# A fused conv-gate and mixture-of-experts kernel: stages in a new order, and the dispatch table broadcast from SBUF rows

## Chip, cores and metric

One Trainium2 chip, all 8 cores. Each core runs the same program on 4 of the 32 images and no core waits for another. The time is device microseconds of the slowest core.

## The reference

For each image (16x16 pixels, 64 channels), all in float32:

```
n = layernorm over channels(x)                       # eps 1e-6
A = covariance of n over the pixels, divided by its trace
y = mean of the rows of sqrt(trace) * NewtonSchulz5(A)     # 64x64 matrix square root
y = relu(conv1(y)); g = sigmoid(conv2(y))            # the input is 1x1, so each conv is one 64x64 product
x = x + g * n
t = layernorm over channels(x)                       # tokens = pixels, eps 1e-5
d = softmax(t @ gate_w + gate_b), top 2 of 16 experts, renormalised
out = x + sum over e of d[e] * ((silu(t @ w1[e]) * (t @ w2[e])) @ w3[e])
```

Every expert is computed for every token; `d` is zero for the 14 experts that a token doesn't use.

## The kernel before

The 4 images of a core are two pairs, numbered 0 and 1; a pair is one tile of 128 partitions by 4 tokens by 64 channels (512 tokens). Each engine has its own program and they meet by semaphores. The order of the first part is written out by hand: `stage_order` sorts the names in `PLACES` by a place for each pair, and each engine walks through that list and does what it has for a stage. Pair 0 runs ahead of pair 1 by some 20 places. The stages are statistics, aggregate, inverse (a power on GpSimd), centre, normalise, transposes, covariance, the Newton steps (`SQUARE_T`, `NEXT_W`, `NEXT_T`), `POOLED`, `CONV1`, `CONV2`, `TANH`, `GATED`, `RESIDUAL`, the token layer norm (`TOKEN_...`), `TOKENS` (transposes of the normalised tokens, L678), `LOGITS` (L690), `TOP`, `PLACES`, `SHARE`, `FIRST` and `WEIGHTS`. Pair 1 goes through this list up to `RESIDUAL`; its token stages are in `LATE`, a table of the step of the expert loop in which they are done. `warm` (L697) issues matmuls whose result nobody reads, so many after the stages named in `WARM_AFTER`.

The expert loop has 16 steps, 8 for each pair, two experts in a step. `expand` (L720) makes both hidden halves of each expert with 512-column matmuls, ScalarE takes the Silu (L379), VectorE the product `hidden` (L537), `project` (L732) multiplies by w3 into a bank where expert 2k takes partitions 0 to 63 and expert 2k+1 the others, VectorE weighs it by the dispatch table (`weigh`, L550), and GpSimd adds it to the sum (L312, L315). VectorE does `hidden` of step n, then late stages, then the weighing of step n-2 (from step 9 on n-1), all in order. `project(n)` waits until step n-2 is weighed. At the end TensorE transposes the sums back (`untranspose_last`, L752), VectorE adds the residual (L565), and SyncE stores.

The dispatch table `disp` holds for each pair and expert a row of 512 weights, the same in 64 partitions. It is made so: GpSimd makes `dtok` (tokens in partitions), TensorE transposes it in step 1 for pair 0 and in step 7 for pair 1 (`AT_DISPATCH`, L707), ScalarE copies the result to `dT` (64 partitions, one for each expert and token block, L370), SyncE writes `dT` to DRAM (L260), waits for it, and issues six broadcasts from DRAM into `disp` (L265), in the parts of `DISPATCH_PARTS`: step 0 of the pair, steps 1 and 2, steps 3 to 7, each for the two halves of the partitions. A row of 512 weights is 2 KB; a pair's table is 2 MB as it lies in `disp`.

```
sp.wait_ge(dispatch_out[q], 16)
for own, arrived in zip(DISPATCH_PARTS[q], disp_in[q]):
    for e in range(2):
        sp.dma_start(disp[halves[e], q, own, :], dispatch_v[e, q, own, :].partition_broadcast(HALF)).then_inc(arrived[e], 16)
```

Of the kernel before, what the change touches and what calls it, by code (L numbers as in the profile page):

```python
# [14 lines left out]
F32 = mybir.dt.float32  # L15
# [8 lines left out]
P = 128  # L24
# [12 lines left out]
DISPATCH_PARTS = ((slice(0, 1), slice(1, 3), slice(3, EP)),) * PAIRS  # L37
# [6 lines left out]
PLACES = {"STATS": (0, 16), "AGGREGATE": (6, 31), "INVERSE": (13, 37), "CENTRE": (13, 41), "NORMALISE": (22, 46), "TRANSPOSE": (29, 53),  # L44
          "ROW_SUM": (27, 51), "SQUARES": (28, 52), "ROW": (34, 58), "KEEP_X": (35, 60), "ROW_TERMS": (36, 63), "KEEP_ROW": (40, 64),
          "TRACE": (50, 77), "COVARIANCE": (41, 65), "INVERSE_TRACE": (55, 83), "ROOT": (62, 91), "FIRST_T": (58, 85), "KEEP_A": (61, 88),
# [4 lines left out]
          "W_VECTOR": (122, 144), "SQUARE_LAST_T": (119, 142), "KEEP_LAST_SQUARE": (123, 146), "KEEP_W_VECTOR": (126, 149),  # L51
          "T_VECTOR": (129, 152), "KEEP_T_VECTOR": (134, 157), "POOLED": (138, 160), "KEEP_POOLED": (143, 188), "CONV1": (147, 191),
          "RELU": (152, 196), "CONV2": (156, 201), "TANH": (161, 205), "GATED": (163, 209), "RESIDUAL": (168, 222), "TOKEN_STATS": (172,),
          "TOKEN_AGGREGATE": (178,), "TOKEN_INVERSE": (185,), "TOKEN_CENTRE": (185,), "TOKEN_NORMALISE": (194,), "TOKENS": (212,), "KEEP_TOKENS_LEFT": (218,), "KEEP_TOKENS_RIGHT": (218,), "LOGITS": (224,), "KEEP_LOGITS": (233,),
          "TOP": (238,), "PLACES": (243,), "SHARE": (248,), "FIRST": (251,), "WEIGHTS": (256,)}

LATE = {"TOKEN_STATS": 0, "TOKEN_AGGREGATE": 0, "TOKEN_INVERSE": 0, "TOKEN_CENTRE": 1, "TOKEN_NORMALISE": 1,
        "TOKENS": 3, "KEEP_TOKENS_LEFT": 3, "KEEP_TOKENS_RIGHT": 3, "LOGITS": 4, "KEEP_LOGITS": 4, "TOP": 4, "PLACES": 5, "SHARE": 5,
        "FIRST": 5, "WEIGHTS": 3}

WARM_AFTER = {("POOLED", 1): 6, ("CONV1", 1): 1, ("TOKENS", 0): 2}
# [4 lines left out]
def stage_order():  # L66

    order = [(at, c, n, name) for n, (name, places) in enumerate(PLACES.items()) for c, at in enumerate(places)]
    return [(name, c) for _, c, _, name in sorted(order)]


def build(nc, x, conv_w1, conv_b1, conv_w2, conv_b2, gate_w, gate_b, ffn_w1, ffn_w2, ffn_w3, out):
    x_v = x.rearrange("b h w c -> (b h w c)").rearrange("(n p f) -> p n f", p=P, f=J * C)
    out_v = out.rearrange("b h w c -> (b h w c)").rearrange("(n p f) -> p n f", p=P, f=J * C)

    dispatch = nc.dram_tensor("dispatch", (PAIRS, E, J, P), F32, kind="Internal").ap()
    dispatch_v = dispatch.rearrange("n (k two) j p -> two n k (j p)", two=2)

    with ExitStack() as ctx:
# [3 lines left out]
        def sem(name):  # L83
# [10 lines left out]
        gw = sb("gw", [C, E])  # L94
# [53 lines left out]
        dT = sb("dT", [E * J, PAIRS, P])  # L148
# [17 lines left out]
            sem("ident_zeroed"), sem("ident_ready"), sem("consts"), sem("eye_made"), sem("eyes_made"), sem("table_loaded"))  # L166
        stats_made, moments_made, spread_made, rstd_made, normalised = (
# [27 lines left out]
        dispatch_out = [sem(f"dispatch_out{q}") for q in range(PAIRS)]  # L195
        disp_in = [[[sem(f"disp_in{q}_{i}_{e}") for e in range(2)] for i in range(len(DISPATCH_PARTS[q]))] for q in range(PAIRS)]
# [8 lines left out]
        parts = [slice(i * W_EXPERTS, (i + 1) * W_EXPERTS) for i in range(W_PARTS)]  # L205

# [35 lines left out]
        def _(sp):  # L242
# [11 lines left out]
            sp.dma_start(gw[:, :], gate_w).then_inc(gw_in, 16)  # L254
# [18 lines left out]
        def _(pool):  # L273
# [9 lines left out]
            def stage_of(stage, c):  # L283
                if stage == "INVERSE":
                    pool.wait_ge(consts, 2 + E)
                    pool.wait_ge(spread_made, c + 1)
                    for i in range(2):
                        own = slice(i * J // 2, (i + 1) * J // 2)
                        nc.gpsimd.tensor_tensor(rstd[:, c, own], spread[:, c, own], minus_half[:, own], ALU.pow).then_inc(rstd_made, 1)  # L289
# [3 lines left out]
                elif stage == "TOKEN_INVERSE":  # L293
                    pool.wait_ge(token_spread_made, c + 1)
                    for i in range(2):
                        own = slice(i * J // 2, (i + 1) * J // 2)
                        nc.gpsimd.tensor_tensor(rstd[:, c, own], spread[:, c, own], minus_half[:, own], ALU.pow).then_inc(token_rstd_made, 1)  # L297
# [28 lines left out]
        def _(act):  # L326
            def stage_of(stage, c):
# [4 lines left out]
                elif stage == "KEEP_X":  # L332
                    act.wait_ge(xn_T, c + 1)
# [60 lines left out]
        def _(dve):  # L394
            nc.vector.memset(ones[:], 1.0).then_inc(eyes_made, 1)
            nc.vector.memset(cT[:, :, 0, 0:1], 1.0).then_inc(eyes_made, 1)
# [9 lines left out]
            def row_statistics(c, done):  # L406
                for j in range(J):
# [3 lines left out]
            def aggregate(c, ready, done, spread_done, eps):  # L411
                dve.wait_ge(ready, c + 1)
                for j in range(J):
                    last = nc.vector.bn_aggr(moments[:, c, j, :], stats[:, c, j, :])
                last.then_inc(done, 1)
                dve.wait_ge(done, c + 1)
                nc.vector.tensor_scalar(spread[:, c, :], moments[:, c, :, 1], eps, None, ALU.add).then_inc(spread_done, 1)  # L417
# [390 lines left out]
```

## Time and profile before

| | us |
|---|---|
| median of 3 runs | 91.29 (91.03 to 91.77) |
| the profiled execution, its own time | 91.09 |
| its span on the slowest core (core 0) | 89.3 |
| spans of all cores | 83.9 to 89.3 |

The profile is of one execution. Its page shows the slowest core; the trace has all cores. Busy time of an engine is the sum over its instructions; the chain that ended last is followed back from the last instruction, at each step to what released it. The clock in the profile is the share of TensorE's clock that was granted; it doesn't tell the two levels (1.2 and 2.4 GHz) apart, which are seen in the duration of equal matmuls. A DMA engine's busy share is the time that its packets took, and can come out a little above 1.

### The profile page before, as it was taken

How to read it: one execution, taken by the hardware profiler on the slowest of the kernel's cores; microseconds unless marked ns; L12 is line 12 of the kernel's file. 1: busy time of each engine (PE TensorE's matmuls, PEld its weight loads, DVE VectorE, ACT ScalarE, POOL GpSimd, SP SyncE). 2: the span in 40 equal slices, each digit the busy share in tenths (PEclk: the TensorE clock that was granted, in tenths of full speed). 3: DMA queues.
4: the chain of work that ended last, by engine and by line, in shares of the span. 5: the costliest groups of instructions: out<-in, count | busy, mean ns of one | idle time of the engine just before them, and what ended most of it. 6: DMA issues, size and time to landing. Idle time of an engine off the chain costs nothing.

```text
span 89.3 us, 1413 instructions; the slowest of 8 cores (83.9 to 89.3 us)
## 1 busy us (share of the span) xinstructions
PE 78.8 (88%) x444; PEld 39.8 (45%) x444; DVE 54.2 (61%) x187; ACT 28.3 (32%) x72; POOL 25.0 (28%) x52
## 2 busy tenths in 40 slices
PE   0059999999999999997599998999999999999980
PEld 0026577899788832321354532233233323322580
DVE  4677544519413566960846799457866853867850
ACT  6033614320120026255033343433543352255000
POOL 5156220000600030600005238613642355055000
PEclk9999999999999999999999999999999999999998
DMA  1449890000000000016399600004898940000011
GB/s 43 96 133 202 174 197 17 7 0 0 0 0 0 0 0 0 22 52 181 117 245 218 130 0 0 4 15 129 212 117 173 227 93 0 0 0 0 0 59 59
DMA packets 7711, 6.52 MB, mean 73 GB/s; under 512 B 2968, under 2 KB 5656, under 8 KB 7704
## 3 DMA queue, kind: packets, MB, share of 16 engines
q1 hardware_dynamic: 7704, 6.44, 32.8%
q8 instruction: 3, 0.05, 0.3%
q14 instruction: 4, 0.03, 0.2%
HBM read 6.11 MB, written 0.33 MB: 72 GB/s over the span
## 4 chain that ended last, share of the span: by engine, by line
PE 75%; DMA 10%; DVE 7%; issue 2%; ACT 2%; POOL 1%; SPq 1%; DVEq 0%; POOLq 0%
PE bank L720 29%; PE bank L732 15%; PE bank L590 8%; PE bank L697 5%; DMA disp<-dispatch 4%; PE bank L678 3%; DMA dispatch<-dT 3%; PE bank L690 3%; PE bank L752 3%; DMA xs<-in_x 2%; PE bank L599 2%; DVE t_buf L550 1%; PE bank L613 1%; PE bank L603 1%; PE bank L606 1%
## 5 line engine op out<-in xcount | busy, mean ns | idle before, releaser
L720 PE MATMUL bank<-xst,w 64*128 64x512 f32 x128 | 34.8, 653 | 0.0
L537 DVE TENSOR_TENSOR g_buf<-s_buf,bank 128x512 f32<-128x512 f32 x32 | 21.8, 686 | 12.3 <-ACT s_buf L379 12.1
L379 ACT ACTIVATE s_buf<-bank 128x512 f32<-128x512 f32 x32 | 19.1, 598 | 28.0 <-PE bank L720 28.0
L720 PEld LDWEIGHTS bank<-xst,w 64*128 64x128 f32 x128 | 13.1, 198 | 17.0 <-DVE g_buf L537 12.9
L732 PE MATMUL bank<-g_buf,w 128*64 128x512 f32 x64 | 17.3, 617 | 2.0 <-DVE t_buf L550 2.0
L315 POOL TENSOR_TENSOR acc<-acc,t_buf 128x512 f32<-128x512 f32 x10 | 12.7, 1271 | 14.7 <-DVE t_buf L550 14.3
L550 DVE TENSOR_TENSOR t_buf<-bank,disp 128x512 f32<-128x512 f32 x16 | 10.9, 684 | 2.8 <-DMA disp<-dispatch 2.3
L732 PEld LDWEIGHTS bank<-g_buf,w 128*64 128x64 f32 x64 | 3.2, 134 | 13.5 <-issue 13.4
L599 PE MATMUL bank<-ident,xn 128*128 128x128 f32 x4 | 1.7, 464 | 5.6 <-DVE xn L426 5.5
L297 POOL TENSOR_TENSOR rstd<-spread,minus_half 128x2 f32<-128x2 f32 x4 | 2.8, 721 | 12.2 <-DVE spread L417 12.2
L312 POOL TENSOR_TENSOR acc<-t_buf 128x512 f32<-128x512 f32 x2 | 2.5, 1274 | 12.2 <-DVE t_buf L550 12.2
L697 PE MATMUL bank<-ident 128*128 128x128 f32 x18 | 4.9, 448 | 0.0
L697 PEld LDWEIGHTS bank<-ident 128*128 128x128 f32 x18 | 4.1, 326 | 0.4 <-issue 0.3
L590 PE MATMUL bank<-cT 64*64 64x65 f32 (+1 forms) x32 | 3.8, 333 | 0.3 <-DVE cT L463 0.2
L303 POOL TENSOR_TENSOR first<-first,shares 128x64 f32<-128x64 f32 x4 | 1.1, 293 | 9.9 <-DVE shares L528 9.9
L289 POOL TENSOR_TENSOR rstd<-spread,minus_half 128x2 f32<-128x2 f32 x4 | 2.8, 709 | 3.6 <-DVE spread L417 3.6
L599 PEld LDWEIGHTS bank<-ident,xn 128*128 128x128 f32 x4 | 0.9, 230 | 6.0 <-issue 5.5
L469 DVE SCALAR_TENSOR_TENSOR cT<-bank,eye 128x64 f32<-128x64 f32 x6 | 1.3, 224 | 3.5 <-PE bank L590 3.5
L690 PEld LDWEIGHTS bank<-gw,xst 64*128 64x128 f32 x16 | 2.7, 256 | 1.0 <-issue 1.0
L678 PE MATMUL bank<-ident,tn 128*64 128x128 f32 x32 | 3.0, 350 | 0.0
L690 PE MATMUL bank<-gw,xst 64*128 64x16 f32 x16 | 2.9, 318 | 0.0
L590 PEld LDWEIGHTS bank<-cT 64*64 64x64 f32 x32 | 2.3, 203 | 1.3 <-DVE cT L463 0.8
(104 smaller groups left out, 72.2 us busy)
## 6 DMA issues: line engine op xcount, KB each, us to landing
disp<-dispatch SPq DMA_DIRECT2D x4, 640.0 KB, 9.8
w<-in_L_ffn_w SPq DMA_DIRECT2D x4, 256.0 KB, 5.0
disp<-dispatch SPq DMA_DIRECT2D x4, 256.0 KB, 5.0
w<-in_L_ffn_w SPq DMA_DIRECT2D x1, 512.0 KB, 5.4
disp<-dispatch SPq DMA_DIRECT2D x4, 128.0 KB, 3.6
xs<-in_x SPq DMA_DIRECT2D x2, 128.0 KB, 2.4
out<-o_buf SPq DMA_DIRECT2D x2, 128.0 KB, 1.7
cw<-in_L_conv_w SPq DMA_DIRECT2D x4, 16.0 KB, 3.0
```

The lines of the kernel that those rows point to most:

```text
L289: nc.gpsimd.tensor_tensor(rstd[:, c, own], spread[:, c, own], minus_half[:, own], ALU.pow).then_inc(rstd_made, 1)
L315: nc.gpsimd.tensor_tensor(acc[:, q, :], acc[:, q, :], t_buf[:, n % T_BUFS, :], ALU.add).then_inc(accumulated, 1)
L379: nc.scalar.activation(s_buf[:, e, :], ps_h1[e][:, :], ACT.Silu).then_inc(silu_done, 1)
L537: nc.vector.tensor_tensor(g_buf[:, n % 2, e, :], s_buf[:, e, :], ps_h2[e][:, :], ALU.mult).then_inc(hidden_made, 1)
L550: nc.vector.tensor_tensor(t_buf[:, n % T_BUFS, :], ps_y[n % 2][:, :], disp[:, q, k, :], ALU.mult).then_inc(weighed, 1)
L590: last = nc.tensor.matmul(to[image, :], left[image, :], right[image, :], start=start, stop=stop)
L599: last = nc.tensor.transpose(act_matrix(c, h * P, P), xn[:, c, h * P:(h + 1) * P], ident[:])
L678: last = nc.tensor.matmul(tokens_psum(c, j)[part, :], tn[:, c, j, :], ident[:], start=True, stop=True)
L690: last = nc.tensor.matmul(logits_psum(j % 2)[:, j // 2, :], xst[0:C, c, j * P:(j + 1) * P], gw[:], start=True, stop=True)
L697: nc.tensor.matmul(bank[3][:, 0:P], ident[:], ident[:], start=True, stop=True)
L720: nc.tensor.matmul(to[e][:, :], w12[rows, i, :], xst[rows, q, :], start=True, stop=True).then_inc(made, 1)
L732: last = nc.tensor.matmul(ps_y[n % 2][part, :], w3[:, 2 * (n % EP) + e, :], g_buf[:, n % 2, e, :], start=True, stop=True)
```

## The change

The order becomes an explicit list `ORDER` of stage and pair. Statistics, aggregate, inverse, centre, normalise, transposes, and likewise gate, residual and the token layer norm are split in two halves of the tokens, each with its own semaphore count, and ordered singly. Pair 1's Newton stages stand later against pair 0's than before; pair 0's gate, residual and token layer norm stand between them. `CONV2`, `TANH`, `GATED` and `RESIDUAL` of pair 1 move into the expert loop (`LATE`). The biases of the two convolutions become stages of their own. Warming matmuls stand singly between pair 1's stages and one in step 0. The logits' weights are padded with zeros from 16 to 128 columns, so the logits fill one bank. The two shares are made on ScalarE instead of VectorE. The second expert of step 0 waits for the logits to be read.

The dispatch table's transpose is made in four parts, so that `dT` has one partition for each expert, with all 512 weights of a pair. The DRAM tensor is gone. For each pair SyncE issues 16 DMAs, one for each expert, each from one partition's row to 64 partitions; the weighing of a step waits for the two rows of that step.

```diff
-PLACES = {"STATS": (0, 16), "AGGREGATE": (6, 31), "INVERSE": (13, 37), "CENTRE": (13, 41), "NORMALISE": (22, 46), "TRANSPOSE": (29, 53),
...
-WARM_AFTER = {("POOLED", 1): 6, ("CONV1", 1): 1, ("TOKENS", 0): 2}
+ORDER = """
...
+    CONV2_BIAS.0 KEEP_POOLED.0 KEEP_VECTOR1.1 CONV1.0 RELU.0 NEXT_W1.1 CONV2.0 TANH.0 NEXT_T1.1 KEEP_W1.1 GATED0.0
+    RESIDUAL0.0 GATED1.0 TOKEN_STATS0.0 RESIDUAL1.0 SQUARE_T2.1 WARM.1 KEEP_SQUARE2.1 KEEP_VECTOR2.1 NEXT_W2.1 WARM.1
+    A_VECTOR.1 KEEP_A_VECTOR.1 NEXT_T2.1 KEEP_W2.1 SQUARE_LAST_T.1 WARM.1 W_VECTOR.1 WARM.1 TOKEN_AGGREGATE0.0
+    TOKEN_INVERSE0.0 KEEP_LAST_SQUARE.1 TOKEN_STATS1.0 KEEP_W_VECTOR.1 TOKEN_AGGREGATE1.0 TOKEN_INVERSE1.0 T_VECTOR.1
+    WARM.1 TOKEN_CENTRE0.0 KEEP_T_VECTOR.1 POOLED.1 TOKEN_CENTRE1.0 TOKEN_NORMALISE0.0 KEEP_POOLED.1 TOKENS0.0
+    TOKEN_NORMALISE1.0 TOKENS1.0 KEEP_TOKENS_LEFT.0 KEEP_TOKENS_RIGHT.0 CONV1_BIAS.1 CONV1.1 CONV2_BIAS.1 RELU.1 WARM.1
+    LOGITS.0 KEEP_LOGITS.0 TOP.0 PLACES.0 SHARE.0 FIRST.0 WEIGHTS.0
+""".split()
+
+LATE = {"CONV2": 0, "TANH": 0, "GATED0": 0, "RESIDUAL0": 0, "GATED1": 0, "RESIDUAL1": 0, "TOKEN_STATS0": 1, "TOKEN_AGGREGATE0": 1, "TOKEN_STATS1": 1,
+        "TOKEN_AGGREGATE1": 1, "TOKEN_INVERSE0": 0, "TOKEN_INVERSE1": 0, "TOKEN_CENTRE0": 2, "TOKEN_CENTRE1": 2, "TOKEN_NORMALISE0": 2,
+        "TOKEN_NORMALISE1": 2, "TOKENS0": 3, "TOKENS1": 3, "KEEP_TOKENS_LEFT": 3, "KEEP_TOKENS_RIGHT": 3, "LOGITS": 4, "KEEP_LOGITS": 4,
+        "TOP": 4, "PLACES": 5, "SHARE": 5, "FIRST": 5, "WEIGHTS": 3}
...
-        gw = sb("gw", [C, E])
+        gw = sb("gw", [C, P])
...
-        dT = sb("dT", [E * J, PAIRS, P])
+        dT = sb("dT", [E, PAIRS, TOK])
...
-        disp_in = [[[sem(f"disp_in{q}_{i}_{e}") for e in range(2)] for i in range(len(DISPATCH_PARTS[q]))] for q in range(PAIRS)]
+        disp_in = [[sem(f"disp_in{q}_{k}") for k in range(EP)] for q in range(PAIRS)]
...
-        def logits_psum(h):
-            return bank[6 + h][:, 0:J // 2 * E].rearrange("p (j e) -> p j e", e=E)
-
-        dispatch_psum = bank[6][0:E * J, 0:P]
+        def logits_psum(c):
+            return bank[(3, 7)[c]][:, :].rearrange("p (j e) -> p j e", e=P)
+
+        dispatch_psum = bank[6][0:E, 0:TOK]
...
                 sp.wait_ge(dT_kept, q + 1)
-                sp.dma_start(dispatch[q].rearrange("e j p -> (e j) p"), dT[:, q, :]).then_inc(dispatch_out[q], 16)
-
-                sp.wait_ge(dispatch_out[q], 16)
-                for own, arrived in zip(DISPATCH_PARTS[q], disp_in[q]):
+                for k in range(EP):
                     for e in range(2):
-                        sp.dma_start(disp[halves[e], q, own, :], dispatch_v[e, q, own, :].partition_broadcast(HALF)).then_inc(arrived[e], 16)
+                        row = dT[2 * k + e:2 * k + e + 1, q, :]
+                        sp.dma_start(disp[halves[e], q, k, :], row.unsqueeze(1).broadcast_to([1, HALF, TOK])).then_inc(disp_in[q][k], 16)
...
+                    act.wait_ge(share_tanh_made, c + 1)
+                    for i, sign in enumerate((1, -1)):
+                        nc.scalar.activation(shares[:, c, i, :], share_tanh[:, c, :], ACT.Copy, bias=0.5, scale=0.5 * sign).then_inc(share_made, 1)
...
+            nc.vector.memset(gw[:, E:P], 0.0).then_inc(gw_padded, 1)
...
-                for own, arrived in zip(DISPATCH_PARTS[q], disp_in[q]):
-                    if k == own.start:
-                        for e in range(2):
-                            dve.wait_ge(arrived[e], 16)
+                dve.wait_ge(disp_in[q][k], 2 * 16)
                 dve.wait_ge(y_made, n + 1)
...
-                        last = nc.tensor.matmul(logits_psum(j % 2)[:, j // 2, :], xst[0:C, c, j * P:(j + 1) * P], gw[:], start=True, stop=True)
+                        last = nc.tensor.matmul(logits_psum(c)[:, j, :], xst[0:C, c, j * P:(j + 1) * P], gw[:], start=True, stop=True)
...
-                nc.tensor.transpose(dispatch_psum, dtok[:, q, :, :].rearrange("p e j -> p (e j)"), ident[:]).then_inc(dispatch_T, 1)
+                for j in range(J):
+                    last = nc.tensor.transpose(dispatch_psum[:, j * P:(j + 1) * P], dtok[:, q, :, j], ident[:])
+                last.then_inc(dispatch_T, 1)
...
+                    elif e:
+                        pe.wait_ge(logits_kept, 1)
```

## Rows read from the trace of the kernel before

**Rows 1.** The page: busy time of each engine, and the chain by engine.

```profile
PE 78.8 (88%) x444; PEld 39.8 (45%) x444; DVE 54.2 (61%) x187; ACT 28.3 (32%) x72; POOL 25.0 (28%) x52
...
PE 75%; DMA 10%; DVE 7%; issue 2%; ACT 2%; POOL 1%; SPq 1%; DVEq 0%; POOLq 0%
```

**Rows 2.** Span and granted clock by core.

```profile
core 0: 89.3 us, clock 0.996
...
core 3: 83.9 us, clock 1.000
```

**Rows 3.** Chain of core 0 in order of time: start us, us, what.

```profile
24.98 1.90 PE bank L678 x16
...
29.64 5.00 PE bank L720 x10
...
35.44 2.74 DMA dispatch<-dT
...
38.71 3.80 DMA disp<-dispatch
...
60.76 1.01 PE bank L732 x4
61.77 1.92 PE bank L720 x8
```

**Rows 4.** The same chain of core 3.

```profile
23.77 0.26 PE bank L666 x4
24.03 0.26 PE bank L590 x4
24.29 1.02 PE bank L678 x16
25.31 0.64 PE bank L697 x4
...
30.97 0.23 PE bank L707
```

**Rows 5.** Timeline of core 0: start, us, engine, line, what, idle before it.

```profile
2.86 0.60 DVE L408 BATCH_NORM_STATS2 stats<-xs 128x6 f32<-128x64 f32 x4 [0.72 <-DMA xs<-in_x]
...
22.38 1.46 POOL L297 TENSOR_TENSOR rstd<-spread,minus_half 128x2 f32<-128x2 f32 x2 [9.28 <-DVE spread L417]
...
34.56 0.30 PE L707 MATMUL bank<-ident,dtok 128*64 128x128 f32 x1
34.66 0.60 ACT L379 ACTIVATE s_buf<-bank 128x512 f32<-128x512 f32 x1 [0.57 <-PE bank L720]
...
35.16 0.26 ACT L370 ACTIVATE dT<-bank 64x128 f32<-64x128 f32 x1
...
42.59 0.69 DVE L550 TENSOR_TENSOR t_buf<-bank,disp 128x512 f32<-128x512 f32 x1 [2.32 <-DMA disp<-dispatch]
...
43.42 1.08 PE L732 MATMUL bank<-g_buf,w 128*64 128x512 f32 x4 [1.58 <-DVE t_buf L550]
...
84.49 0.69 DVE L550 TENSOR_TENSOR t_buf<-bank,disp 128x512 f32<-128x512 f32 x1 [0.37 <-PE bank L732]
```

**Rows 6.** Timeline of SyncE's queue on core 0.

```profile
38.20 3.73 SPq L265 DMA_DIRECT2D disp<-dispatch  x6
...
84.14 3.31 SPq L268 DMA_DIRECT2D out<-o_buf  x2
```

**Rows 7.** Stretch of core 0: busy us, granted clock, DMA share, GB/s last.

```profile
48.00:50.00 2.00, 2.00 (x15) 1.67 (x15) 1.20 (x7) 0.00 (x0) 0.02 (x1) 1.00 1.07 215
```

**Rows 8.** The same view of core 1, half a microsecond.

```profile
42.00:42.50 0.50, 0.50 (x6) 0.21 (x4) 0.46 (x2) 0.04 (x1) 0.00 (x0) 1.00 0.45 180
```

**Rows 9.** DMA of core 0: issues by line, then landing times of the table.

```profile
disp<-dispatch SPq DMA_DIRECT2D x4, 128.0 KB, 3.6
dispatch<-dT SPq DMA_DIRECT2D x2, 32.0 KB, 2.3
...
DMA to landing us min/median/max: 2.8/5.0/11.4
```

More of the change, by code:

```diff
@@ L205, in build @@
         parts = [slice(i * W_EXPERTS, (i + 1) * W_EXPERTS) for i in range(W_PARTS)]
+        blocks = [slice(h * J // 2, (h + 1) * J // 2) for h in range(2)]
         def by_token(t, c):
@@ L283, in stage_of @@
             def stage_of(stage, c):
-                if stage == "INVERSE":
+                if stage[:-1] == "INVERSE":
+                    h = int(stage[-1])
+                    own = blocks[h]
                     pool.wait_ge(consts, 2 + E)
[L286 to L289, printed above, removed]
+                    pool.wait_ge(spread_made, 2 * c + h + 1)
+                    nc.gpsimd.tensor_tensor(rstd[:, c, own], spread[:, c, own], minus_half[:, own], ALU.pow).then_inc(rstd_made, 1)
                 elif stage == "ROOT":
@@ L292, in stage_of @@
                     nc.gpsimd.tensor_tensor(root[:, c:c + 1], variance[:, c:c + 1], half[:], ALU.pow).then_inc(root_made, 1)
[L293 to L297, printed above, removed]
+                elif stage[:-1] == "TOKEN_INVERSE":
+                    h = int(stage[-1])
+                    own = blocks[h]
+                    pool.wait_ge(token_spread_made, 2 * c + h + 1)
+                    nc.gpsimd.tensor_tensor(rstd[:, c, own], spread[:, c, own], minus_half[:, own], ALU.pow).then_inc(token_rstd_made, 1)
                 elif stage == "WEIGHTS":
@@ L506, in stage_of @@
                     dve.wait_ge(logits_made, c + 1)
-                    for h in range(2):
-                        last = nc.vector.tensor_tensor(lg[:, c, h:J:2, :], logits_psum(h), gb[:].unsqueeze(1).broadcast_to([P, J // 2, E]), ALU.add)
-                    last.then_inc(logits_kept, 1)
+                    nc.vector.tensor_tensor(lg[:, c], logits_psum(c)[:, :, 0:E], gb[:].unsqueeze(1).broadcast_to([P, J, E]), ALU.add).then_inc(logits_kept, 1)
                 elif stage == "TOP":
@@ L525, in stage_of @@
                                                 places[:, c, :, i].unsqueeze(2).broadcast_to([P, J, E]), ALU.is_equal).then_inc(first_found, 1)
-                    dve.wait_ge(share_tanh_made, c + 1)
-                    for i, sign in enumerate((1, -1)):
-                        nc.vector.tensor_scalar(shares[:, c, i, :], share_tanh[:, c, :], 0.5 * sign, 0.5, ALU.mult, ALU.add).then_inc(share_made, 1)
             def hidden(n, e):
@@ L595, in stage_of @@
                 one = slice(c, c + 1)
-                if stage == "TRANSPOSE":
-                    for h in range(2):
-                        pe.wait_ge(normalised, 2 * c + h + 1)
-                        last = nc.tensor.transpose(act_matrix(c, h * P, P), xn[:, c, h * P:(h + 1) * P], ident[:])
-                    last.then_inc(xn_T, 1)
+                if stage[:-1] == "TRANSPOSE":
+                    pe.wait_ge(normalised, 2 * c + k + 1)
+                    nc.tensor.transpose(act_matrix(c, k * P, P), xn[:, c, k * P:(k + 1) * P], ident[:]).then_inc(xn_T, 1)
                 elif stage == "ROW":
@@ L649, in stage_of @@
                     per_image(dve_vector(c, AT_POOL), cT[:, c, NEWTON, 1:1 + C], t_vec[:, one]).then_inc(pool_made, 1)
+                elif stage == "CONV1_BIAS":
+                    pe.wait_ge(cb1_in, 16)
+                    pe.wait_ge(vec15_made, c + 1)
+                    for image in halves:
+                        first_row = slice(image.start, image.start + 1)
+                        nc.tensor.matmul(act_vector(c, AT_CONV1)[image, :], cb1[first_row, :], ones[first_row, 0:1], start=True, stop=False)
                 elif stage == "CONV1":
@@ L652, in stage_of @@
                         pe.wait_ge(cw1_in[h], 16)
-                    pe.wait_ge(cb1_in, 16)
-                    for image in halves:
-                        first_row = slice(image.start, image.start + 1)
-                        nc.tensor.matmul(act_vector(c, AT_CONV1)[image, :], cb1[first_row, :], ones[first_row, 0:1], start=True, stop=False)
                     pe.wait_ge(pooled_kept, c + 1)
                     per_image(act_vector(c, AT_CONV1), cw1, pooled[:, one], start=False).then_inc(conv1_made, 1)
-                elif stage == "CONV2":
-                    for h in range(2):
-                        pe.wait_ge(cw2_in[h], 16)
+                elif stage == "CONV2_BIAS":
                     pe.wait_ge(cb2_in, 16)
```

141 lines of the change are left out of this document (71 added, 70 removed), and 4 rows, old and new, of the table PLACES.

## The prediction

> **What bounds the kernel now.** I read the page first: TensorE is busy 88% of the span of the slowest core, and the chain of work that ended last is 75% TensorE and 10% DMA [rows 1]. So the kernel is bound by matmuls, with one place where DMA sets the pace. Second, the spans by core: core 0 takes 89.3 us and core 3 takes 83.9 us for the same program [rows 2]; what separates them is worth finding. Third, the chains of both cores in order of time. On core 0 the sixteen token transposes take 1.90 us and the first ten expanding matmuls 5.00 us, 500 ns each; on core 3 the same sixteen transposes take 1.02 us, and in the steady loop eight expanding matmuls take 1.92 us, 240 ns each [rows 3, 4]. The granted clock is 1.00 throughout, and the factor of two is that of TensorE's two levels, 1.2 and 2.4 GHz: core 0 runs slow from the warming matmuls to about 34.6 us, core 3 doesn't. Fourth, the one DMA wait: core 0 copies the transposed table to SBUF by 35.4 us, writes it to DRAM (2.74 us), reads it back (3.80 us), and the first weighing starts at 42.59 us after VectorE has idled 2.32 us [rows 3, 5]. TensorE loses 1.58 us by it [rows 5]. From there on a step costs 1.92 + 1.01 = 2.93 us of matmuls [rows 3], sixteen times, and the table's rows are there in time.
>
> The profiled execution took 91.09 us, 1.79 us more than its span; the median of the runs is 91.29 us. I add 1.79 us to every span below.
>
> **The change, conv and layer-norm part.** Removed from the path ahead of the first expanding matmul: the second pair's last convolution (0.26 us of bias matmuls and 0.26 us for the rest on core 3) and three of the four warming matmuls behind the token transposes, 0.64 us for four, so 0.48 us [rows 4]. Gated product, residual, statistics, centring and normalising of pair 0 now go in halves, so the second half's work covers the first half's wait for GpSimd; two powers took 1.46 us there in a row [rows 5], and the transposes can start behind one of them, 0.7 us earlier. Sum on a core at the fast level: 0.26 + 0.26 + 0.48 + 0.7 = 1.7 us. Between nothing (VectorE now alternates with pair 1's Newton steps, and the half not hidden comes back) and about 3 us (the whole chain of pair 0 also starts earlier, since it is put ahead of pair 1's) I take 1.7. What moved into step 0 (second pair's convolution, gate, residual) lies under that step's matmuls and the waits for Silu; if that cover were gone it would cost the 0.5 us named above once.
>
> Denser warming: six single warming matmuls are put between pair 1's Newton products, which on cores 0, 1, 2 and 4 could keep the fast level. Core 0 reached its dispatch transpose at 34.56 us, core 3 at 30.97 us [rows 4, 5], so this is worth up to 3.6 us on the slowest core and nothing on core 3.
>
> Wide logits: 128 columns instead of 16, eight matmuls. The trace has the same weights (64x128) with 128 columns in the token transposes, 1.02 us for sixteen [rows 4]; so eight cost at most about 0.5 us of columns behind weight loads that the narrow ones need as well. I cost it at nothing, bound 0.5 us. Moving the shares from VectorE to ScalarE, four transposes instead of one (0.23 us [rows 4] each at most, narrower here) and a copy of 16x512 instead of 64x128 (0.60 us as the other 512-column copies, against 0.26 us [rows 5]) together put the table's readiness 0.6 us later, on a path that gains more than that. The added zeroing of 64x112 for the wide weights ends long before VectorE's first statistics, ahead of which it waits 0.72 us for the input [rows 5], so it is free; uncovered it would cost some 0.1 us.
>
> So core 3 would transpose at 30.97 - 1.7 = 29.3 us; the transpose to the end of the copy took 35.42 - 34.56 = 0.86 us [rows 5], now 0.6 us more, and the first table DMA is issued at about 30.8 us.
>
> **The change, table part.** Removed: one 32 KB DMA to DRAM, 2.74 us with its landing, and six broadcasts. Added: sixteen DMAs for each of two pairs, each reading one row of 2 KB in a single SBUF partition 64 times. Issue first: six took 3.73 us on the queue of SyncE, 0.62 us each [rows 6]; two per step are 1.24 us against 2.93 us of matmuls, and sixteen are 9.9 us. Nothing urgent is queued behind them on SyncE: the first output store is due at 84 us. This part alone is hidden.
>
> Then the reading. All 16 DMA engines now ask one partition for the same row. The trace of before has no such transfer; all its sources are DRAM or 64 and more partitions. The bounds are far apart. Optimistic: the row is as quick to read as the DRAM rows that are now read 64 times, 215 GB/s with the engines 1.07 busy [rows 7]; 131072 bytes take 0.61 us. Pessimistic: the row gets only what one engine gets when all sixteen are busy, 215 / (16 x 1.07) = 12.6 GB/s, 10.4 us. Between them: the memory side of one partition is as wide as one engine, and gives what an engine moves when nothing is in its way. The quickest stretch that I find is core 1 at 42.0 us, 180 GB/s with the engines 0.45 busy: 180 / (16 x 0.45) = 25.0 GB/s [rows 8], or 5.24 us a row. I take this one. A transfer's source so far was spread over 64 partitions or more or over DRAM, and sixteen engines drew on it at once; with one partition as the source that spread is gone, and a single requester's width is the row nearest to a single source, between ends that are 17 times apart. The Trainium skill says as much, more strongly: SBUF — State Buffer, section "Door 1: The DMA port swizzle", puts partitions 0 to 3 (with 32 to 35) on one port with an asymptote of 27.2 GB/s. By that figure a row costs 4.82 us, 32 rows 154 us and the whole 194 us; no run here shows it yet.
>
> Each step needs two rows, 10.5 us, against 2.93 us of matmuls: DMA becomes the bound. VectorE stands in the weighing of step k, behind it the hidden product of the next step, behind that TensorE and GpSimd. Pair 1's rows are issued in step 7, behind the weighing of step 3, when eight rows of pair 0 are still queued, so the 32 rows run without a gap. Sum: first issue 30.8; latency 2.2 us (the quickest 128 KB broadcast landed in 2.8 us [rows 9] less 0.61 of its own); 32 x 5.24 = 167.8; last weighing to the end 89.3 - 84.49 = 4.8 us [rows 5]; that is a span of 205.6 us. TensorE idles most of each step and I expect the slow level, as core 0 shows it behind a stretch with gaps, so the last sums cost some 0.9 us more. With 1.8 us around the span: 208 us. The conv part's gain is in the first term only, and is 1 to 3% of this.
>
> **The rivals.**
> 1. The row is read at the rate of DRAM rows, and everything is faster. For it: engines seem to be the limit in the DRAM case (busy share 1.07), and nothing in the trace forbids it. Against it: one partition instead of a memory with many channels. Time: core 3's span 83.9 less 1.7 gives 82.2, plus 1.8 is 84 us; the 2.32 us wait of core 0 is gone, as a first row lands at 30.8 + 0.6 + 3.6 = 35 us [rows 9] and the third step's matmuls come later. If the warming doesn't hold the fast level on some core, its share of 3.6 us stays and it is 86 to 87 us. It is decided by one number: at t us a row the span is 37.8 + 32 t, and reaches 89.3 us only at t = 1.6 us, 81 GB/s; below 1.47 us (half of 2.93) the matmuls hide it wholly.
> 2. Something between: rows of different partitions are read side by side, or a partition is twice as wide, t = 2.6 us. Then 37.8 + 83.9 + 1.8 = 123 us. For it: the queue holds rows of several partitions at a time. Against it: all of them are issued in one queue in the order of the rows, so the engines should ask for the same rows at about the same time.
> 3. The row is worse than one engine, 10.4 us: 37.8 + 332.8 + 1.8 = 372 us. For it only that sixteen readers collide; nothing in the trace shows a loss by collision beyond sharing.
> 4. The gains of the conv part don't come and the table costs a little: no change. It needs t near 1.6 us, a narrow window.
>
> **How the numbers follow.** The row at one engine's width, 5.24 us (4.6 to 5.5, so 187 to 216 us): 0.58. Between (rival 2, 95 to 187 us): 0.08. Over 216 us: 0.06. As quick as DRAM (rival 1, 80 to 90 us): 0.25. No change: 0.03. A difference under 1% is about what a measurement of this kernel can't tell from none. Slower is 0.58 + 0.08 + 0.06 = 0.72, same 0.03, faster 0.25. The forecast is the likeliest case, 208 us, whose own range is 187 to 216. To leave out no more than 2 in 10 the range has to take in most of rival 1 as well: from 83 us (below it lies about 0.1) to 216 us.
>
> **What would show each step right or wrong.** In the issues by line, the broadcast from the table's SBUF rows should land later with each row, the last of a pair some 80 us after its issue, and the slices should show 25 to 27 GB/s moved with all engines called busy from 33 us to the end; a rate over 81 GB/s refutes the main step. VectorE's weighing should be released by that DMA in nearly every step, in total over 100 us of idle time. The first table DMA should be issued near 30.8 us on all cores, and the spans of the cores should lie closer together than 5.4 us. The token transposes should take 1.0 us, not 1.9, on core 0 if the warming works; if they take 1.9, that part failed. The prediction is wrong in sign if a row lands within 1.5 us of the one before it.

## The result

The changed kernel takes 179.52 us (179.23 to 179.96), the kernel before in the same series 91.16 us (90.45 to 91.77): a ratio of 1.970, 95% interval 1.955 to 1.985. The profiled execution took 179.37 us with a span of 177.6 us on core 6; the other cores lie between 175.4 and 176.8 us. Medians here are of all executions of a kernel, and ratios leave out those in which some cores, often half of them, ran some per cent slower, as happens now and then to either kernel. It is slower, as forecast, at 179.5 us against 208.

The page of the changed kernel first: busy time, two rows of slices (granted clock; GB/s), and the chain by engine. [rows 1] are their counterpart.

```profile
PE 107.9 (61%) x446; PEld 49.5 (28%) x446; DVE 54.0 (30%) x194; ACT 29.3 (17%) x76; POOL 25.0 (14%) x52
...
PEclk9999999999858566857669655856995795665555
...
GB/s 68 153 189 23 4 0 0 0 21 26 28 27 39 28 29 29 50 27 27 30 44 26 29 45 28 27 27 49 27 27 33 44 27 27 45 26 28 26 44 30
...
SPq 67%; PE 17%; DMA 10%; DVE 2%; issue 1%; POOL 1%; ACT 1%; DVEq 0%; POOLq 0%
```

From the tenth slice on the core moves 26 to 33 GB/s, in most slices 26 to 28, with a single slice of 39 to 50 every three or four, while the DMA engines are called 0.8 to 0.9 busy. TensorE has gone from 88% to 61% of the span, and the chain now runs through the queue of SyncE. Its longest wait (us in total, times, longest) says for whom:

```profile
DVE t_buf L547 <- DMA disp<-dT: 95.5, 16, 8.1
```

And the DMA issues by line (KB each, us from issue to landing):

```profile
disp<-dT SPq DMA_DIRECT2D x32, 128.0 KB, 15.5
```

VectorE waits 95.5 us in its 16 weighings, once in every one of them, where it waited 2.32 us before [rows 5]. A row of the table lands 15.5 us after its issue, where a broadcast from DRAM took 3.6 us [rows 9]. The chain of core 6 in order of time shows the pace (start us, us, what):

```profile
24.05 1.91 PE bank L676 x16
...
29.49 3.63 PE bank L720 x8
33.12 0.41 PE bank L587 x4
33.53 0.72 PE bank L693 x2
...
36.50 0.55 SPq L265
...
76.25 4.84 SPq L265
...
81.13 4.85 SPq L265
...
86.03 3.58 SPq L265
...
89.65 2.15 SPq L265
...
91.84 4.85 SPq L265
...
156.65 15.74 DMA disp<-dT
...
172.42 0.70 DVE t_buf L547
...
173.16 1.98 PE bank L752 x8
```

The first two issues take 0.6 us each; from the third on each takes 1.9 to 4.9 us, so SyncE is held back, and the distance of its issues is the pace of the rows. Two come 4.85 us plus 0.04 us apart, 131072 / 4.89 = 26.8 GB/s; then one of 3.6 us and one of 2.2 us; then it starts again. This period of four rows takes 15.6 us; the others take 15.8 to 18.9 us, and from the issue at 39.73 us to the last at 156.65 us the mean is 4.18 us a row. The rows of experts lie in partitions 0 to 15 in order. The reading, which the experiments test: four neighbouring partitions share a way out, and at each border the engines that are ahead already draw on the next one. The stretches of two microseconds show it (busy us of PE, PEld, DVE, ACT, POOL, granted clock, DMA share, GB/s):

```profile
44.00:46.00 2.00, 0.00 (x0) 0.00 (x0) 0.00 (x0) 0.00 (x0) 0.00 (x0) 1.00 0.86 26
...
50.00:52.00 2.00, 2.00 (x14) 1.19 (x12) 0.39 (x1) 0.00 (x0) 0.00 (x0) 0.50 0.93 28
...
56.00:58.00 2.00, 0.00 (x0) 0.00 (x0) 0.33 (x1) 0.41 (x1) 0.00 (x0) 1.00 0.98 57
```

26 GB/s inside a group, 57 GB/s when two groups are drawn on. The second line shows TensorE's granted clock at 0.50, its lower level, after it stood idle from 44 to 48 us; 55 of its 75 us of work between 37 and 172 us are done there. So here the granted clock does tell the level, while at the start of the program it reads 1.00 at the lower level too: the eight rows of expanding matmuls at 29.49 us take 3.63 us, against 1.92 us in the steady loop [rows 3].

### The profile page after: what moved, and what is told of

The parts are those of the page before. It is cut to its first block, busy times and chain, and to the rows that moved or that the text cites. A ratio compares the mean times of both kernels' runs of the same rounds, so it can differ in the third digit from the quotient of the medians.

```text
span 177.6 us, 1454 instructions; the slowest of 8 cores (175.4 to 177.6 us)
## 1 busy us (share of the span) xinstructions
PE 107.9 (61%) x446; PEld 49.5 (28%) x446; DVE 54.0 (30%) x194; ACT 29.3 (17%) x76; POOL 25.0 (14%) x52
## 3 DMA queue, kind: packets, MB, share of 16 engines
HBM read 1.91 MB, written 0.26 MB: 12 GB/s over the span
## 4 chain that ended last, share of the span: by engine, by line
SPq 67%; PE 17%; DMA 10%; DVE 2%; issue 1%; POOL 1%; ACT 1%; DVEq 0%; POOLq 0%
SPq L265 67%; DMA disp<-dT 9%; PE bank L587 5%; PE bank L693 3%; PE bank L720 3%; DMA xs<-in_x 1%; PE bank L752 1%; PE bank L676 1%; PE bank L686 1%; POOL rstd L289 1%; PE bank L608 1%; PE bank L598 1%; PE bank L601 1%; PE bank L612 0%; PE bank L662 0%
## 5 line engine op out<-in xcount | busy, mean ns | idle before, releaser
L720 PE MATMUL bank<-xst,w 64*128 64x512 f32 x128 | 48.0, 871 | 24.3 <-DVE g_buf L537 24.3
L732 PE MATMUL bank<-g_buf,w 128*64 128x512 f32 x64 | 25.5, 886 | 25.1 <-DVE t_buf L547 25.1
L547 DVE TENSOR_TENSOR t_buf<-bank,disp 128x512 f32<-128x512 f32 x16 | 11.1, 692 | 95.5 <-DMA disp<-dT 95.5
L720 PEld LDWEIGHTS bank<-xst,w 64*128 64x128 f32 x128 | 16.9, 265 | 50.4 <-DVE g_buf L537 41.0
L537 DVE TENSOR_TENSOR g_buf<-s_buf,bank 128x512 f32<-128x512 f32 x32 | 20.8, 681 | 3.2 <-ACT s_buf L382 3.1
L732 PEld LDWEIGHTS bank<-g_buf,w 128*64 128x64 f32 x64 | 4.3, 178 | 41.1 <-issue 41.0
L752 PE MATMUL bank<-eye,t_buf 128*128 128x64 f32 x16 | 3.9, 428 | 9.5 <-DVE t_buf L547 9.5
L752 PEld LDWEIGHTS bank<-eye,t_buf 128*128 128x128 f32 x16 | 3.6, 328 | 9.8 <-DVE t_buf L547 9.8
L686 PE MATMUL bank<-gw,xst 64*128 64x128 f32 x16 | 4.1, 438 | 0.0
L752 PE MATMUL bank<-eye,acc 128*128 128x64 f32 x8 | 2.2, 432 | 2.6 <-POOL acc L315 2.6
L676 PEld LDWEIGHTS bank<-ident,tn 128*64 128x64 f32 x32 | 3.4, 227 | 1.2 <-issue 1.2
## 6 DMA issues: line engine op xcount, KB each, us to landing
disp<-dT SPq DMA_DIRECT2D x32, 128.0 KB, 15.5
```

Of the source, the lines that this page charges most:

```text
L537: nc.vector.tensor_tensor(g_buf[:, n % 2, e, :], s_buf[:, e, :], ps_h2[e][:, :], ALU.mult).then_inc(hidden_made, 1)
L547: nc.vector.tensor_tensor(t_buf[:, n % T_BUFS, :], ps_y[n % 2][:, :], disp[:, q, k, :], ALU.mult).then_inc(weighed, 1)
L676: last = nc.tensor.matmul(tokens_psum(c, j)[part, :], tn[:, c, j, :], ident[:], start=True, stop=True)
L686: last = nc.tensor.matmul(logits_psum(c)[:, j, :], xst[0:C, c, j * P:(j + 1) * P], gw[:], start=True, stop=True)
L720: nc.tensor.matmul(to[e][:, :], w12[rows, i, :], xst[rows, q, :], start=True, stop=True).then_inc(made, 1)
L732: last = nc.tensor.matmul(ps_y[n % 2][part, :], w3[:, 2 * (n % EP) + e, :], g_buf[:, n % 2, e, :], start=True, stop=True)
```

## The experiments

**The table part taken back.** The changed kernel with the table through DRAM (the DRAM tensor, the single transpose and the wait for each part come back with it):

```diff
-                for k in range(EP):
-                    for e in range(2):
-                        row = dT[2 * k + e:2 * k + e + 1, q, :]
-                        sp.dma_start(disp[halves[e], q, k, :], row.unsqueeze(1).broadcast_to([1, HALF, TOK])).then_inc(disp_in[q][k], 16)
+                sp.dma_start(dispatch[q].rearrange("e j p -> (e j) p"), dT[:, q, :]).then_inc(dispatch_out[q], 16)
+                sp.wait_ge(dispatch_out[q], 16)
+                for own, arrived in zip(DISPATCH_PARTS[q], disp_in[q]):
+                    for e in range(2):
+                        sp.dma_start(disp[halves[e], q, own, :], dispatch_v[e, q, own, :].partition_broadcast(HALF)).then_inc(arrived[e], 16)
```

> The changed kernel with the dispatch table through DRAM as before (one transpose, 32 KB out, six broadcasts back); everything else stays changed. Theory 1, the table part is the whole loss: in the changed kernel the last 32 rows took 36.5 to 172.4 us, and without that stretch this kernel stands at the time of before, 91 us, or somewhat under it. Its first table DMA is issued at 35 to 36 us as in the changed kernel (31.8 to 35.4 us before), because the token transposes took 1.91 us on all eight cores there; so no core is at the fast level early and I expect 89 to 92 us with all cores within 2 us of each other. Rival, the reordered conv part costs or blocks something by itself: over 94 us. Rival, the conv part gains what was forecast: 84 to 86 us.

Measured: 91.36 us (90.94 to 93.2) against 91.44; ratio 1.004, interval 0.9997 to 1.0083. Everything else of the change together is worth nothing. The longest and the shortest span of this kernel's cores:

```profile
core 0: 89.7 us, clock 0.995
core 1: 87.2 us, clock 0.996
```

The token transposes in the chain of core 0:

```profile
24.03 1.91 PE bank L686 x16
```

And the first issue for its table in the queue of SyncE:

```profile
36.10 0.51 SPq L267 DMA_DIRECT2D dispatch<-dT  x1
```

All eight cores take 1.91 us for the token transposes (four took 1.0 us before, as core 3 in [rows 4]) and issue the table at 35.05 to 36.10 us. Their spans are 87.2 to 89.7 us: the four quick cores of before are gone and the slow ones are as they were. It is so in all ten executions: no core ends under 86.9 us, where twelve of the 13 of the kernel before have one at 83.7 to 84.5 us.

**The table part alone** on the kernel before: the first experiment's edit the other way round.

> The kernel before with only the table part of the change: the table transposed in four parts into 16 partitions, 32 DMAs from one partition's row each, the DRAM tensor gone. Theory 1: the rows alone set the time, 176 to 180 us, less where a core issues its first row at 31.8 us instead of 36; the rows' issues stand 4.85 us apart. Rival, it is the meeting of rows and new order that costs: under 140 us.

Measured: 178.61 us (178.50 to 178.72); ratio 1.966, interval 1.958 to 1.973. Its chain by engine is that of the changed kernel:

```profile
SPq 68%; PE 16%; DMA 11%; DVE 2%; ACT 1%; issue 1%
```

1.966 x 1.004 = 1.974 is the 1.970 of the whole: the two parts don't meet, and the rows are the loss.

**The same rows in the same 16 partitions, in another order.**

```diff
-                        row = dT[2 * k + e:2 * k + e + 1, q, :]
+                        at = (2 * k + e) % 4 * 4 + (2 * k + e) // 4
+                        row = dT[at:at + 1, q, :]
```

(with the table's columns permuted by GpSimd to match)

> The changed kernel with the same 16 rows in the same 16 partitions, but expert i lies in partition 4 * (i mod 4) + i div 4, so that two rows issued one behind the other never lie in the same group of four partitions. The issues in the changed kernel go 4.85, 4.85, 4.2, 2 us apart and again, in fours. Theory A, a group of four partitions shares one way out of 26.8 GB/s: now engines that are ahead read from another group, up to four groups at once, a row takes 1.3 to 2.5 us, the time is 95 to 125 us. Theory B, each single partition is the limit (then a boundary would show at every row, not at every fourth) or all engines stay together at one row: 4.3 to 4.9 us a row, 175 to 200 us.

Measured: 115.49 us, ratio 1.277 (1.261 to 1.292). No byte, DMA or partition has changed, only which rows stand behind each other, and 64 us are gone. Two stretches of core 7, columns as above:

```profile
84.00:88.00 4.00, 3.55 (x16) 1.26 (x16) 1.56 (x3) 1.19 (x2) 1.02 (x2) 1.00 0.91 61
88.00:92.00 4.00, 3.00 (x12) 0.88 (x12) 1.56 (x4) 1.20 (x2) 0.99 (x1) 1.00 0.91 62
```

And the landing times of its rows:

```profile
DMA to landing us min/median/max: 6.2/7.8/9.9
```

61 GB/s where one group gave 26.8, so 2.3 groups at a time on average. This shows that the limit belongs to a group of partitions: a limit of each single partition would have left the time as it was. That the group has four comes from the period of four rows in the changed kernel.

**The rows in 16 groups**, expert i in partition 4i:

```diff
-                        row = dT[2 * k + e:2 * k + e + 1, q, :]
+                        row = dT[4 * (2 * k + e):4 * (2 * k + e) + 1, q, :]
```

(with `dtok` and `dT` four times as wide in experts, zeros between)

> The changed kernel with expert i's row in partition 4i, so 16 rows in 16 groups of four partitions (0 to 60); the weights between are zeros. Theory A: rows behind each other are on different ways out, as many groups as engines are spread over; if partitions p and p + 32 share one way, eight of them. A row takes under 1.5 us, the matmuls hide it, and the time is 86 to 95 us. Theory B (one row at a time whatever the place): as the changed kernel, 175 to 180 us. Between the two, if the sixteen engines stay bunched: 110 to 150 us, with more than the 27 GB/s of the changed kernel but less than 80.

Measured: 116.10 us, ratio 1.277 (1.270 to 1.283), the same as with four groups. Spreading wider buys nothing. The chain of this kernel shows an even pace:

```profile
86.13 2.10 SPq L265
...
88.28 2.08 SPq L265
```

The reason that the traces point to is how many rows are in flight: 7.8 us to landing over 2.15 us between issues is 3.6 rows, and in the changed kernel 15.5 over (172.4 - 37) / 32 = 4.2 us is 3.7. So the engines can be spread over three or four rows at the most, however far apart the rows lie. That the queue's depth makes it so is an inference; I have not varied it, and the next run speaks against a fixed number of DMAs.

**Eight copies of each row**, so that one DMA has eight groups to draw on:

```diff
-                        row = dT[2 * k + e:2 * k + e + 1, q, :]
-                        sp.dma_start(disp[halves[e], q, k, :], row.unsqueeze(1).broadcast_to([1, HALF, TOK])).then_inc(disp_in[q][k], 16)
+                        at = (2 * k + e) // 4 * 32 + (2 * k + e) % 4
+                        rows = dT[at:at + 29:4, q, :]
+                        sp.dma_start(disp[halves[e], q, k, :], rows.unsqueeze(1).broadcast_to([8, 8, TOK])).then_inc(disp_in[q][k], 16)
...
+                    for j in range(J):
+                        both = [first[:, c, i, j].rearrange("p (a b) -> p a b", b=4).unsqueeze(2).broadcast_to([P, 4, 8, 4]) for i in range(2)]
+                        last = nc.gpsimd.tensor_tensor(dtok[:, c, j], both[0], both[1], ALU.add)
```

> The changed kernel, but the table's transpose makes each expert's row eight times, in partitions 32 * (i div 4) + (i mod 4) + 4 r, r from 0 to 7, and each of the 32 DMAs reads all eight copies (eight destination partitions from each). GpSimd writes the eight copies in four operations for each pair, about 1 us more ahead of the transpose. Interleaving the rows of the changed kernel gave 60 GB/s, 2.15 us a row, with 3.6 rows in flight. Theory A, groups of four partitions (26.8 GB/s each) limit the reading and only the rows in flight can spread: now a single DMA draws on eight groups, a row takes 0.6 to 1.2 us, the matmuls hide it, 88 to 92 us. Theory B, 60 GB/s is a limit of SBUF-to-SBUF transfers of this kind whatever the source: about 115 us as with the interleaved rows. The DMA may run on 8 engines only; alone at 25 GB/s each that is still 200 GB/s.

Measured: 90.65 us (90.40 to 92.49), ratio 0.997 (0.994 to 0.9998). The slow table is gone with the same 32 DMAs from SBUF. Two stretches of core 2:

```profile
42.00:44.00 2.00, 2.00 (x19) 0.97 (x17) 1.75 (x3) 0.94 (x2) 0.00 (x0) 1.00 0.53 132
44.00:46.00 2.00, 2.00 (x18) 0.95 (x14) 1.02 (x2) 0.79 (x2) 0.29 (x1) 1.00 0.52 131
```

And its instructions that write or read `disp` (duration min/median/max, first and last start):

```profile
L266 SPq DMA_DIRECT2D disp<-dT x32: 597/597/703, 36.3 to 66.4; - x32
L551 DVE TENSOR_TENSOR t_buf<-bank,disp x16: 671/682/691, 41.7 to 83.9; 128x512 f32<-128x512 f32 x16
```

132 GB/s is 0.99 us a row, under the 1.47 us that a step allows, and no weighing waits for a DMA. The DMA share is 0.53, half the engines. This is what the Trainium skill (DMA: Bandwidth & Descriptors, section "Why a DMA increments its semaphore by 16 and not by 1") says of a transfer whose slowest dimension is 8 on one side: the number of engines is the largest up to 16 that divides both, here 8; the trace agrees. Why each of the eight moves 16.5 GB/s and not 25 stays open. So does what bounds the DMAs in flight: SyncE has issued all sixteen of pair 0 by 46.7 us, none in more than 0.70 us, while at 132 GB/s from about 37.5 us on some nine of them can have been moved, which leaves about seven in flight (an estimate from these rows).

**The warming.** Four runs ask why no core of the changed order reaches 2.4 GHz early. Seven warming matmuls more ahead of everything, in the new order and in the old one, both with the table through DRAM:

```diff
             pe.wait_ge(eyes_made, 5)
+            for _ in range(7):
+                nc.tensor.matmul(bank[3][:, 0:P], ident[:], ident[:], start=True, stop=True)
```

> The changed kernel with the table through DRAM (91.4 us), and seven warming matmuls (128x128) more, put ahead of everything while TensorE waits for its input from 1.8 to 5.5 us. Theory 1, TensorE falls to or stays at 1.2 GHz because it was idle early and then works in short pieces: it starts the conv stages fast and keeps it, the matmuls between 5.5 and 24 us take 60% of their time, 84 to 87 us. Theory 2, the conv stages' small matmuls do not hold the fast level: early matmuls at 0.25 us for a moment, then 0.41 again before 20 us, token transposes 1.91 us, 91 us. If the warming delays the first transposes: up to 92 us.

> The kernel before (91.4 us) with the same seven early warming matmuls as in the new order. It tells what the old order is worth at the same level of the clock. Theory 1 (it starts fast and keeps it): 85 to 88 us, about 1.7 us above the new order with early warming, which is the gain I forecast for the reordering at equal clock. Theory 2 (not held): 91 us, half of the cores fast at the token transposes as before.

Measured: new order 91.03 us, ratio 0.9975 (0.993 to 1.002); old order 91.26 us (90.72 to 91.81), with no interval. Theory 2: the level isn't held. Core 0 of the new order has the same small Newton products at either level (start us, us, engine, line, what):

```profile
9.72 0.33 PE L597 MATMUL bank<-cT 64*64 64x65 f32 x4
...
11.50 0.48 PE L597 MATMUL bank<-cT 64*64 64x65 f32 x4
```

Its granted clock reads 1.00 up to 10 us and 0.50 from 12 to 30 us. In the traces of both, all eight cores take 1.9 us for the token transposes; in the new order they start at 22.7 to 24.1 us, in the old one at 24.6 to 25.2. That the early block cost the old order its quick cores is not shown: in its three other executions three, one and one of the eight cores end at 83.7 to 84.6 us.

The single warming matmuls ahead of the token transposes doubled (there are five of them; my prediction and the expectation say six):

> The changed kernel with the table through DRAM (91.4 us) and each of the six single warming matmuls ahead of the token transposes doubled: two in a row at each place. Theory 1, the warming of the change was too thin, and the old one was six in one block: with twelve in half of the stretch the token transposes take 1.0 us on at least half of the cores, first table DMA at 32 to 34 us, 87 to 90 us for the slowest core. Theory 2, it is the moment and not the number that counts: all cores stay slow and the six more, 0.48 us each at the slow level, push the token transposes 2 to 3 us back: 93 to 94 us.

Measured: 92.25, 93.22, 94.77 and 95.67 us; ratio 1.020 (1.010 to 1.030), from the first two. In its trace the token transposes start at 26.1 to 26.3 us and still take 1.91 us on all cores. Five more matmuls of this kind in short pieces between others cost their own time, some 2 us, and bring nothing.

The five replaced by six in one block, as the kernel before has them, table through DRAM:

```diff
-    WARM.1 TOKEN_CENTRE0.0 KEEP_T_VECTOR.1 POOLED.1 TOKEN_CENTRE1.0 TOKEN_NORMALISE0.0 KEEP_POOLED.1 TOKENS0.0
+    TOKEN_CENTRE0.0 KEEP_T_VECTOR.1 POOLED.1 TOKEN_CENTRE1.0 TOKEN_NORMALISE0.0 KEEP_POOLED.1 WARM.1 WARM.1 WARM.1 WARM.1 WARM.1 WARM.1 TOKENS0.0
```

> The changed kernel with the table through DRAM (91.4 us), its five single warming matmuls ahead of the token transposes replaced by six in one block right ahead of them, as many as the kernel before has there. Theory 1, it was the block that brought four of eight cores of the kernel before to the fast level by 23 us: here too some cores take 1.0 us for the token transposes and have the table out by 32 us, and the slowest stay at 88 to 89 us of span, 90 to 92 us. Theory 2, the moment decides and not the form: all eight cores take 1.9 us for them, as with the singles, 91 to 92 us.

Its four executions took 88.83, 91.82, 91.92 and 92.14 us, too uneven for an interval; the traces of the cores say more. Core 2, then core 4:

```profile
22.02 2.86 PE bank L703 x12
24.88 1.33 PE bank L686 x16
...
27.30 0.97 PE bank L696 x7
```

```profile
22.05 2.86 PE bank L703 x12
24.91 1.91 PE bank L686 x16
...
28.56 1.79 PE bank L696 x7
```

The same work with the same start on both; on core 2 the level rises during the token transposes, on core 4 not before the expert loop. Six cores are like core 2 by the logits (0.97 us for seven) and issue the table at 33.1 to 33.8 us, with spans of 85.2 to 86.8; cores 4 and 6 issue it at 36.7 and 36.6 us and take 89.9 and 90.4. Which cores are late, and how many, changes: in the four executions two, none, three and five of the eight take 89.0 to 90.4 us, all others 85.2 to 87.0 us, and the one with none is the one of 88.83 us. Theory 1: the block raises most cores where singles raise none, and the slowest core sets the time. The block also stands later than the singles did; its form and its place were not tried apart.

**Put together.** Eight copies, seven early warming matmuls, singles as they are; and the same with the five in one block:

> The changed kernel with eight copies of each table row and the seven early warming matmuls, singles left where they are. The early ones brought six of eight cores to the token transposes 0.5 to 1.4 us sooner in the new order with the table through DRAM, but one core not at all, and the slowest decides: 90 to 91 us, at best 89.5. Rival, the two gains add up on all cores: 88 to 89 us.

> The changed kernel with eight copies of each table row (90.7 us), seven warming matmuls ahead of the input, and the five single warming matmuls between pair 1's stages moved into one block right ahead of the token transposes. If one block turns TensorE fast where singles do not, some cores show 1.0 us for the token transposes and issue the table at 32 to 33 us; the slowest core decides, so 87 to 90 us. If it makes no difference: 89 to 91 us, as with the singles.

Measured: 90.87 us, ratio 0.998 (0.993 to 1.003), and 90.91 us (90.82 to 91.40), no interval. Spans of the second are 84.8 to 88.3 us in the profiled execution, where one core is at the slow level in its logits (1.79 us); in the three others three to six cores take 88.0 us or more. So the last run makes the block longer and leaves the early ones out:

```diff
-    WARM.1 TOKEN_CENTRE0.0 KEEP_T_VECTOR.1 POOLED.1 TOKEN_CENTRE1.0 TOKEN_NORMALISE0.0 KEEP_POOLED.1 TOKENS0.0
+    TOKEN_CENTRE0.0 KEEP_T_VECTOR.1 POOLED.1 TOKEN_CENTRE1.0 TOKEN_NORMALISE0.0 KEEP_POOLED.1 WARM.1 WARM.1 WARM.1 WARM.1 WARM.1 WARM.1 WARM.1 WARM.1 TOKENS0.0
```

> The changed kernel with eight copies of each table row, and its five single warming matmuls ahead of the token transposes replaced by eight in one block right ahead of them; no early ones. With six in a block and the table through DRAM, six of eight cores were at the fast level by 27.5 us and had spans of 85.2 to 86.8 us, and the two others 90 us. Two more should bring all cores there: the block costs 1 us more on TensorE, the direct table saves about 1 us of stall, so spans of 85 to 87 us and 87 to 89 us for the slowest core. Rival, one core still stays slow: 90 to 92 us, no better than before.

Measured: 89.81 us (89.65 to 90.49) against 91.16, ratio 0.987 (0.982 to 0.991). It beats both kernels (how much of that is the block's and how much the direct table's, this run alone doesn't say), and its cores lie within 0.6 us of each other in the profiled execution (86.5 to 88.0 us over all 48 spans of its six executions); the ends are

```profile
core 1: 87.4 us, clock 1.000
...
core 3: 86.8 us, clock 1.000
```

The chain of core 1 has the block of eight, then token transposes that turn fast on the way, fast logits (0.97 us on all eight cores) and the table's transpose:

```profile
22.04 3.71 PE bank L697 x16
25.75 1.37 PE bank L680 x16
...
28.22 0.97 PE bank L690 x7
...
33.67 0.66 PE bank L708 x4
```

## Why the prediction was right, and where its steps missed

**The main step, right in mechanism.** One partition as the source gives about what one engine moves, and DMA becomes the bound. Measured inside a group: 4.89 us a row, 26.8 GB/s, where I took 5.24 us from the quickest stretch of one engine, 25.0 GB/s [rows 8]. The Trainium skill (SBUF — State Buffer, "Door 1: The DMA port swizzle") puts four neighbouring partitions, with the four that lie 32 higher, on one port of 27.2 GB/s; the trace agrees on the number (26.8) and on the four, by the period of four rows, and no run here tests the 32.

**The term that was mis-sized: 32 rows one after the other.** From the first issue to the last weighing it is 172.4 - 36.5 = 135.9 us, less the 2.2 us of latency 133.7, or 4.18 us a row, where the sum has 167.8 us. Of the 34 us between them, 32 x (5.24 - 4.89) = 11 us are the width of the source, and 32 x (4.89 - 4.18) = 23 us the overlap at each border between groups. I named that overlap as rival 2 and argued it away with the order of the queue: all engines would ask for the same rows at the same time. They don't quite; 3.7 rows are in flight, and where those lie in two groups both are drawn on. With rows interleaved the rival came true for the most part, 115 us against its 123.

**The first issue, wrong.** I had 30.8 us; it is 36.5 us on core 6 and 35.2 us on the quickest. Two steps failed. First the warming, which I let bring all cores to the level of core 3: none got there, and the logits and the first expanding matmuls run at the slow level (3.63 us for eight) as on core 0 of [rows 3]. Second the path itself. The token transposes start at 24.05 us; before, they start at 24.29 us on the quick core 3 [rows 4] and at 24.98 us on core 0 at the slow level [rows 3]. At equal level 0.9 us came of the 1.7, and 0.24 us against the core that I had taken. The single warming matmuls in between take 0.72 us each and fill what the shorter path had freed. (One term was misread: the trace has two rows for each of these matmuls, so the four warming rows behind the transposes are two matmuls, of which one went, 0.32 us and not 0.48.) Behind the transposes a term that I had put at nothing stands on the path: pair 1's convolution and a warming matmul in step 0 take 0.41 + 0.72 = 1.13 us of TensorE's chain ahead of the table, not hidden under anything; my bound for it was 0.5 us. From the start of the transposes to the first issue it is 12.45 us, before on core 0 10.46 us; these 2.0 us are the 1.13 us, the 0.6 us that I had put for the wider copy, and smaller things, and they use up the gain, as the 91.36 us of the first experiment say. Together +5.7 us. The last weighing to the end is 177.6 - 172.4 = 5.2 us against 5.7.

208 - 34.1 + 5.7 - 0.5 = 179.1 us; measured 179.37 in the profiled execution. The time lies in the wide range of 83 to 216 us, but under the likeliest case's own, 187 to 216 us, and so in the band of 95 to 187 us that I had given 0.08. The two misses pull in opposite directions, and the larger one was the overlap; without the late first issue the time would have been some 174 us. That the sign and the bound came right is the mechanism; that the total came as near as 14% under the forecast is in part luck, since the misses cancel in part.

**What I had named as signs.** The weighings are released by the DMA every time, and the rate is 26 to 33 GB/s with peaks of 39 to 50 that I hadn't named. The spans lie within 2.2 us of each other, as I said. I expected over 100 us of idle time of VectorE and it is 95.5. I expected the last row of a pair some 80 us after its issue; it is 15.5 us, since SyncE holds its issues back: the queue, not the transfer, is where the rows wait. The first issue near 30.8 us and the token transposes of 1.0 us on core 0 were the signs of the conv part, and both failed.

**The rival on the other side.** The row isn't read at the rate of a DRAM row. But the direct table itself is sound: with eight copies in eight groups no weighing waits, and the time is 90.65 us (ratio 0.997) where the table through DRAM gives 91.36 us (ratio 1.004) in the same order.

## What to carry to other kernels

Before a DMA reads one SBUF row many times, divide its bytes by some 27 GB/s and compare with the step that consumes it. Groups of four partitions read side by side help by less than their number: rows spread over four or sixteen groups gave 61 / 26.8 = 2.3 times the rate, eight copies 132 / 26.8 = 4.9 times. If one group is too slow, put copies of the row in other groups rather than more DMAs in the queue. Where cores of one program end 5 us apart, look for equal matmuls with two durations, and judge warming by the slowest core: one block of eight right ahead of the work did what five or ten in short pieces over the stretch before it did not. And a part that is costed from the quickest core is not gained until all cores are there.

## What the runs showed of the hardware that I had not expected

- SyncE's queue stands still when DMAs are slow: 3.6 to 3.7 DMAs of 128 KB were in flight whether one took 4.2 or 2.15 us. The issue itself then takes up to 4.85 us instead of 0.6. With eight copies some seven were in flight and no issue was held back, so it isn't a fixed number of DMAs.
- The order of rows alone, with every byte the same, moved the time from 179.5 to 115.5 us.
- Five warming matmuls spread between short ones raised the level on no core by the token transposes, in the changed kernel, in the one with the table through DRAM, and in that with their number doubled. Six in a block had raised it on six cores by the logits in the profiled execution and on three to eight by the spans of all four; with eight in a block it was up on all eight cores by the logits, and all 48 spans of six executions are 86.5 to 88.0 us.
